# Gate weights on GpSimd, a re-cut front and end, new orders, and products of constants in rounds 3 to 6

## What was changed

Seven things are changed together.

- The cast of the indices and the two gate weights of each tile go from VectorE to GpSimd.
- The pieces of the experts' second bias (`bias_pieces`) are made two steps a round in rounds 1 to 4 instead of in one run in round 6, and `b2` travels with another block of weights. The clearing of `Vb` is cut into four.
- Keys and values of tile 0 are made one round earlier, and VectorE and TensorE begin with 5 products of zeros.
- In groups 3 to 6 TensorE makes 2 products of constants after `turn_x` and 3 after `query`.
- Out inputs: 9 groups instead of 8, up to two a round; the shares of five of the seven other groups are multiplied in the rounds as well. The last round is 78 instead of 79.
- `TAIL` has 18 parts instead of 17, four of them added by VectorE.
- The order of operations is new on all four engines, with new lags for some and a new `USES`.

```diff
-NW = 8
-TAIL = [("dve", 0, 2), ("pe", 32, 4), ("pool", 2, 4), ("pe", 36, 4), ("pool", 6, 4), ...
+TAIL = [("dve", 0, 2), ("pe", 36, 4), ("pool", 2, 4), ("pe", 40, 4), ("pool", 6, 4), ("pe", 44, 4), ("dve", 30, 2), ...
+NW, EARLY = 9, 5
+WARM = 5
+KEEP = 7
-FIRST, LAST = 0, NT + 16
+LAST_STEP = NT + L3 - 1 + LAG["sB"]
+FIRST, LAST = 0, NT + 15
...
 # TensorE
             def keys_values(i):
                 t = i - LAG["kv"]
-                if not on(t):
+                if t == 0 or not -1 <= t < NT:
                     return
                 b = bank(i, "kv")
+                t = max(t, 0)
...
+            def keep_busy(j, count):
+                if not 3 <= j < KEEP:
+                    return
+                e.wait_ge(sig("bo0"), 1)
+                for _ in range(count):
+                    e.matmul(lstm[:, 256:384], ident, ident, start=True, stop=True, skip_group_check=True)
...
             def turn_x(i):
...
+                keep_busy(j, 2)
             def query(i):
...
+                keep_busy(j, 3)
...
+            def out_inputs(i, u):
+                g = 2 * (i - LAST_STEP + 6) + u
+                if not 0 <= g < NW + EARLY:
+                    return
+                if g >= NW:
+                    inputs_share(g - NW)
+                    return
+                b = bank(i, f"wx{u}")
...
+            e.wait_ge(sig("zeros"), 1)
+            for n in range(WARM):
+                e.matmul(lstm[:, 0:256], acc[:, 0, :], acc[:, :, :], start=True, stop=True)
...
             for i in range(FIRST, LAST):
+                turn_e(i, 0)
+                experts(i, 1)
                 step(i, 1)
+                turn_e(i, 3)
                 gate(i)
-                turn_e(i, 2)
                 turn_w(i)
                 turn_r(i)
-                out_inputs(i)
+                turn_e(i, 2)
                 hidden(i, 0)
-                turn_e(i, 1)
+                out_inputs(i, 0)
                 scores(i)
                 hidden(i, 1)
                 cell_inputs(i)
-                expert_bias(i)
+                turn_e(i, 1)
                 keys_values(i)
                 step(i, 0)
                 values(i)
+                query(i)
+                expert_bias(i)
+                out_inputs(i, 1)
                 experts(i, 0)
-                turn_e(i, 3)
                 turn_x(i)
-                turn_e(i, 0)
-                experts(i, 1)
                 project(i)
-                query(i)
...
-            for m in range(1, 5):
-                inputs_share(m)
             e.wait_ge(sig("cU"), 1)
...
 # VectorE
-            def gate_float(i):
...
-                e.tensor_copy(tif[:, t % 2, :], tix[:, t % 2, 0:2]).then_inc(sig("tif"), 1)
-            def gate_weights(i):
...
-                for n, w in ((0, wa), (1, wb)):
-                    m = e.scalar_tensor_tensor(w[:, s, :], iota, tif[:, s, n:n + 1],
-                                               top[:, s, n:n + 1].to_broadcast([P, 8]), ALU.is_equal, ALU.mult)
...
-                if i == FIRST + 6:
-                    bias_pieces()
+                if FIRST + 1 <= i < FIRST + 5:
+                    bias_pieces(2 * (i - FIRST) - 2)
+                    bias_pieces(2 * (i - FIRST) - 1)
...
+            for adder, lo, n in TAIL:
+                if adder == "dve":
+                    e.tensor_tensor(cx[:, lo:lo + n, :], cx[:, lo:lo + n, :],
+                                    ENDS[6][:, 0:128].unsqueeze(1).to_broadcast([P, n, 128]),
+                                    ALU.add).then_inc(sig("pre_dve"), 1)
...
 # GpSimd, gate_sum
-                e.wait_ge(sig("wab"), t + 1)
+                e.wait_ge(sig("tix"), t + 1)
+                e.tensor_copy(tif[:, s, :], tix[:, s, 0:2]).then_inc(sig("tif"), 1)
+                e.wait_ge(sig("tif"), t + 1)
+                e.tensor_scalar(wa[:, s, :], iota, tif[:, s, 0:1], top[:, s, 0:1], ALU.is_equal, ALU.mult)
+                e.tensor_scalar(wb[:, s, :], iota, tif[:, s, 1:2], top[:, s, 1:2], ALU.is_equal,
+                                ALU.mult).then_inc(sig("wab"), 1)
...
-                if i == FIRST + 6:
-                    e.memset(Vb[:, 0, :, :, :, :, :], 0.0).then_inc(sig("cleared"), 1)
+                if FIRST + 6 <= i < FIRST + 10:
+                    e.memset(Vb[:, 0, i - FIRST - 6, :, :, :, :], 0.0).then_inc(sig("cleared"), 1)
```

More of the change, by code:

```diff
@@ L23 @@
 PIECES = 72
-NW = 8
-TAIL = [("dve", 0, 2), ("pe", 32, 4), ("pool", 2, 4), ("pe", 36, 4), ("pool", 6, 4), ("pe", 40, 4), ("pool", 10, 4),
-        ("pe", 44, 4), ("pool", 14, 4), ("pe", 48, 4), ("pool", 18, 4), ("pe", 52, 4), ("pool", 22, 4),
-        ("pe", 56, 4), ("pool", 26, 4), ("pe", 60, 4), ("pool", 30, 2)]
+TAIL = [("dve", 0, 2), ("pe", 36, 4), ("pool", 2, 4), ("pe", 40, 4), ("pool", 6, 4), ("pe", 44, 4), ("dve", 30, 2),
+        ("pool", 10, 4), ("pe", 48, 4), ("pool", 14, 4), ("dve", 32, 2), ("pe", 52, 4), ("pool", 18, 4),
+        ("pe", 56, 4), ("pool", 22, 4), ("pe", 60, 4), ("pool", 26, 4), ("dve", 34, 2)]
+SIDE = [k for k, part in enumerate(TAIL) if part[0] != "pe"]
+MINE = [k for k, part in enumerate(TAIL) if part[0] == "pe"]
+NW, EARLY = 9, 5
+WARM = 5
+KEEP = 7
 WK, WK1, WV, WV1 = range(4)
@@ L33 @@
 BQ, BK, B1, BF, BI, BC, CI = 0, 1, 2, 10, 11, 12, 13
-WIDTHS = [512, 161, 528, 1024, 1152, 256, 1152]
+WIDTHS = [512, 161, 656, 1024, 1024, 256, 1152]
 L1, L2, L3 = 5, 8, 13
-LAG = {"sB": 2, "gate": 1, "e2": 4, "turnw": 2, "rt": 4, "wx": 3, "h0": 2, "e1": 3, "S": 2, "h1": 2,
[8 rows of a table removed]
+LAG = {"e0": 4, "y1": 3, "sB": 2, "e3": 4, "gate": 1, "turnw": 2, "rt": 4, "e2": 4, "h0": 2, "wx0": 3,
[8 rows of a table added]
 OFF = (0, L1, L2, L3)
-FIRST, LAST = 0, NT + 16
+LAST_STEP = NT + L3 - 1 + LAG["sB"]
+FIRST, LAST = 0, NT + 15
 SPAN = {"C": (0, NT), "N": (0, NT + L3), "A": (0, NT + L2), "F": (L1, NT), "Z": (L3, NT),
-        "W": (NT + L3 - NW, NW)}
-USES = [("gate", "sc", 1, "F", 1, 1), ("e2", "ET2", 4, "A", 1, 1), ("turnw", "weT", 2, "F", 1, 1),
[7 rows of a table removed]
+        "W0": (LAST_STEP - 6 - LAG["wx0"], (NW + 1) // 2), "W1": (LAST_STEP - 6 - LAG["wx1"], NW // 2)}
+USES = [("e0", "ET0", 4, "A", 1, 1), ("y1", "xm", 3, "F", 1, 1), ("e3", "ET3", 4, "A", 1, 1),
[7 rows of a table added]
 PLACE = {u[0]: k for k, u in enumerate(USES)}
@@ L103, in build @@
         w1 = wgt[3][:, :].rearrange("p (e d) -> p e d", e=E)
-        w2 = wgt[4][:, 0:1024].rearrange("p (e d) -> p e d", e=E)
-        b2 = wgt[4][0:PIECES, 1024:1152]
+        w2 = wgt[4][:, :].rearrange("p (e d) -> p e d", e=E)
+        b2 = wgt[2][0:PIECES, 528:656]
         wq1 = wgt[5][:, 0:128]
@@ L116, in build @@
         mv = sb("mv", [P, 2, 4, 2])
+        half = sb("half", [P, 4])
         ones = sb("ones", [P, 8])
+        nm = sb("nm", [P, 2, 4])
         ve = sb("ve", [P, 2, 4])
-        nm = sb("nm", [P, 2, 4])
         mr = sb("mr", [P, 2, 4])
@@ L185, in bank_of, with end_bank @@
             return banks[(len(USES) * (j + LAG["S" if name[0] == "S" else name]) + PLACE[name]) % 7]
+        last = bank_of("turnx", NT + L3 - 1)
+        ENDS = [b for b in banks[0:7] if b is not last] + [last, lstm]
+        def end_bank(k):
+            return ENDS[MINE.index(k) % EARLY] if k in MINE else ENDS[5 + 2 * (SIDE.index(k) % 2)]
         def sync_program(e):
@@ L433, in out_inputs, with inputs_share, cell_share @@
                                  skip_group_check=True)
-                m.then_inc(sig("wx"), 1)
+                m.then_inc(sig(f"wx{u}"), 1)
+            def inputs_share(m):
+                lo = TAIL[MINE[m]][1]
+                if m == 0:
+                    for name, reader, _, chain, step, first in USES:
+                        if name != "turnx":
+                            e.wait_ge(sig(reader), step * (SPAN[chain][1] - 1) + first)
+                if m >= EARLY:
+                    e.wait_ge(sig("out"), MINE[m - EARLY] + 1)
+                e.wait_ge(sig("xT"), lo + 4 + L3)
+                for n in range(4):
+                    e.matmul(end_bank(MINE[m])[:, 128 * n:128 * n + 128], cx[:, lo + n, :], wT[:, WX, :], start=(n == 0),
+                             stop=False, skip_group_check=True)
+            def cell_share(m):
+                e.matmul(end_bank(MINE[m])[:, :].rearrange("p (t d) -> p t d", t=4), ident,
+                         cU[:, :].unsqueeze(1).to_broadcast([P, 4, 128]), start=False, stop=True,
+                         skip_group_check=True).then_inc(sig("pre_pe"), 1)
             def cell_inputs(i):
@@ L461, in step @@
                 m.then_inc(sig("z"), 1)
[L464 to L478, removed]
+            e.wait_ge(sig("zeros"), 1)
+            for n in range(WARM):
+                e.matmul(lstm[:, 0:256], acc[:, 0, :], acc[:, :, :], start=True, stop=True)
             e.wait_ge(sig("in_w1"), 16)
             for i in range(FIRST, LAST):
-                if i == FIRST + 1:
+                if i == FIRST + 2:
                     project_bias()
+                turn_e(i, 0)
```

(165 more changed lines are left out.)

20 lines of the change are left out of this document (removed), and 30 rows, old and new, of tables (LAG, USES).

## The computation

```python
x = x + L0_xattn(layernorm(x), ctx, ctx, ...)      # 16 heads of 8, softmax(q k / sqrt(8)) v, with biases
x = x + L0_ffn(layernorm(x), ...)                  # 8 experts, the two best by gate score:
    scores = xf @ W_gate + b_gate
    topk_val, topk_idx = top_k(scores, 2)
    w = einsum('nk,nke->ne', topk_val, one_hot(topk_idx, 8))
    h = relu(einsum('nd,edh->neh', xf, W1) + b1)
    y = einsum('neh,ehd->ned', h, W2) + b2
    out = einsum('ned,ne->nd', y, w)
x = x + L1_xattn(layernorm(x), ctx, ctx, ...)      # again 16 heads of 8, no biases
x = x + L1_ffn(layernorm(x), ...)                  # a cell over the sequence, then the outputs:
    ft = sigmoid(xt @ wf.T + c @ uf.T + bf); it = sigmoid(xt @ wi.T + c @ ui.T + bi)
    gt = tanh(xt @ wc.T + c @ uc.T + bc); c = ft * c + it * gt
    h = tanh(einsum('tbi,oi->tbo', x, wo) + c_final @ uo.T + bo)
```

## Baseline

| | |
|---|---|
| time, median of 3 executions | 869.86 us |
| time of the profiled execution | 869.94 us |
| its span | 868.2 us |
| TensorE matmul busy | 836.5 us (96%) |
| TensorE weight loads busy | 745.8 us (86%) |
| VectorE busy | 789.6 us (91%) |
| ScalarE busy | 782.3 us (90%) |
| GpSimd busy | 624.0 us (72%) |
| mean granted clock of TensorE | 0.991 |

### Profiler output for the unedited kernel

One profiled execution on the slowest core, in us unless ns is written; L12 is line 12 of the kernel. 1 busy time (PEld: TensorE's weight loads), 2 busy tenths in 40 slices (PEclk: granted clock), 3 DMA queues, 4 the chain that ended last, 5 costly groups with the idle time before them and its releaser, 6 DMA issues. The chain is left out here.

```text
span 868.2 us, 41445 instructions
## 1 busy us (share of the span) xinstructions
PE 836.5 (96%) x15262; PEld 745.8 (86%) x15262; DVE 789.6 (91%) x2965; ACT 782.3 (90%) x2488; POOL 624.0 (72%) x1098
## 2 busy tenths in 40 slices
PE   5699999999999999999999999999999999999887
PEld 3488899999999999999999999999999999898765
DVE  4789999999999999999999999999999999999834
ACT  4699999999999999999999999999999999888754
POOL 4777887777877787777777777778777877766514
PEclk9999999999999999999999999999999999999999
DMA  9400000000000000000000000000000000000005
GB/s 337 165 3 2 3 3 4 3 4 3 3 3 3 3 3 4 3 3 4 3 4 3 3 4 3 3 4 3 4 3 3 3 3 4 3 4 2 3 2 194
DMA packets 6822, 17.68 MB, mean 20 GB/s; under 512 B 736, under 2 KB 2016, under 8 KB 6624
## 3 DMA queue, kind: packets, MB, share of 16 engines
q1 hardware_dynamic: 6336, 14.50, 4.4%
q10 hardware_dynamic: 288, 0.53, 0.2%
HBM read 10.84 MB, written 4.19 MB: 17 GB/s over the span
## 5 line engine op out<-in xcount | busy, mean ns | idle before, releaser
L1072 POOL TENSOR_TENSOR h<-Ex 128x512 f32<-128x512 f32 (+1 forms) x144 | 165.9, 1152 | 43.0 <-ACT Ex L613 42.4
L806 DVE TENSOR_REDUCE mx<-ps 128x8 f32<-128x512 f32 (+1 forms) x288 | 173.4, 623 | 14.5 <-PE ps L308 13.7
L820 DVE TENSOR_TENSOR Ex<-ps,mx 128x512 f32<-128x512 f32 (+1 forms) x288 | 172.7, 620 | 0.0
L323 PE MATMUL ps<-w,Ex 128*128 128x128 f32 x1024 | 164.0, 278 | 4.4 <-DVE Ex L820 2.9
L624 ACT ACTIVATE ET<-ps 128x512 f32<-128x512 f32 (+1 forms) x288 | 163.4, 567 | 1.2 <-PE ps L323 0.9
L613 ACT ACTIVATE Ex<-Ex 128x512 f32<-128x512 f32 (+1 forms) x288 | 164.4, 597 | 0.0
L1056 POOL TENSOR_TENSOR rs<-ve,half 128x4 f32<-128x4 f32 (+3 forms) x77 | 70.4, 914 | 128.5 <-DVE ve L796 125.8
L930 DVE SCALAR_TENSOR_TENSOR acc<-ps,we,acc 128x128 f32<-128x128 f32 x448 | 151.8, 339 | 6.0 <-PE ps L409 3.4
L662 ACT ACTIVATE hT<-ps,w 128x128 f32<-128x128 f32 x512 | 147.1, 382 | 3.4 <-PE ps L388 2.9
L388 PEld LDWEIGHTS ps<-xT,w 128*128 128x128 f32 x1024 | 124.2, 191 | 24.6 <-issue 24.6
L409 PE MATMUL ps<-w,hT 128*128 128x128 f32 x1024 | 141.8, 281 | 1.1 <-DVE Ex L820 1.0
(11 more groups left out here) (105 smaller groups left out, 1800.3 us busy)
## 6 DMA issues: line engine op xcount, KB each, us to landing
out_dram<-x SPq DMA_DIRECT2D x15, 256.0 KB, 2.7
cx<-ctx_dram SPq DMA_DIRECT2D x7, 512.0 KB, 12.7
x<-x_dram SPq DMA_DIRECT2D x7, 512.0 KB, 13.6
w<-weights_dram SPq DMA_DIRECT2D x2, 576.0 KB, 7.6
w<-weights_dram SPq DMA_DIRECT2D x1, 512.0 KB, 5.4
w<-weights_dram ACTq DMA_DIRECT2D x1, 264.0 KB, 3.7
w<-weights_dram ACTq DMA_DIRECT2D x1, 256.0 KB, 3.2
cx<-ctx_dram SPq DMA_DIRECT2D x1, 256.0 KB, 5.5
```

The costliest lines, as they stand in the source:

```text
L323: m = e.transpose(b[:, 128 * n:128 * n + 128], Ex[:, j % 2, r, 128 * n:128 * n + 128], ident)
L806: e.tensor_reduce(mx[:, j % 2, r, 4 * lo:4 * hi], b[:, 256 * lo:256 * hi].rearrange("p (j k) -> p j k", k=64), AX.X, ALU.max).then_inc(sig ...
L820: e.tensor_tensor(Ex[:, j % 2, r, 256 * lo:256 * hi].rearrange("p (j k) -> p j k", k=64), b[:, 256 * lo:256 * hi].rearrange("p (j k) -> p ...
L1072: e.tensor_tensor(u, v[:, :, :, 0:32], v[:, :, :, 32:64], ALU.add).then_inc(sig("half1"), 1)
```

## Timing with the edit

Faster: a run takes 1.7% less time than it did.

The changed kernel takes 853.57 us (median of 4 executions, 853.23 to 853.99) against 868.69 us on the same chip; the ratio is 0.9831, with a 95% interval of 0.9811 to 0.9851. That is about 15 us less. The profiled execution has a span of 851.4 us, where before it was 868.2 us. These two executions lie 16.7 us apart, 1.6 us more than the medians: the profiled one before is the longest of its four (869.94 us), the one after the shortest (853.23 us).

What follows compares the result with a forecast made beforehand. The prediction took TensorE to set the pace in the filled rounds, busy 259.82 of 260 us. It summed 869.9 - 3.5 - 3.3 + 1.5 - 4.5 + 2 = 862.1, shaded to 861.5 us; range 854 to 869 us.

Steps and rivals of the forecast that it cites:

- the front: First rounds, to about 50 us: 3.5 us off for a wait, 3.3 us off for half clock, 1.5 us charged for products.
- a shade of 0.6: Draining rounds: shorter stretches of half clock take the summed 862.1 us down to 861.5 us.
- the same number of products each round keeps the middle as it is: Filled rounds: TensorE sets the pace with unchanged products, so no gain; new orders could move it either way.
- What the prediction said of VectorE: Filled rounds: moving two gate operations and the cast to GpSimd frees an engine nobody waits for long; nothing expected.
- its way to the other side: Filled rounds: new order costs TensorE 0.2 us in each of some 60, 12 us, ending about 873 us; slower had chance 0.10.
- The stall in the front: 35 to 40 us: TensorE waits 3.68 us for reciprocals behind VectorE's bias pieces; cutting these into pairs takes 3.5 us off.
- The dip goes too: Two slices after 40 us: TensorE's reduced clock (0.51 and 0.80) disappears if the wait goes and products keep it busy, 3.3 us.
- The added products keep TensorE at work: Early rounds with a fairly empty TensorE: 20 added products as a condition for full clock, charged 1.5 us.
- The first tanh comes some 6 us sooner: End: spreading the output input shares leaves two groups behind the last step, so tanh starts some 6 us sooner.
- Of the 6 us about 4.5 remain: End: VectorE's adds then bind, 18 parts with three additions ahead, so about 4.5 us of gain are kept.
- 2 us back: Draining rounds: five to six groups moved there find only part of their room idle, costing 2 us.

Runs made afterwards that it cites:

- three moves: Kernel before, TensorE only: gate product after four transposes, other transposes ahead of hidden products, expert bias product behind the attention values; 864.16 us against 867.90.

## Afterwards

### Why the prediction was right about the direction and wrong about the size

The prediction said faster, 861.5 us with a range of 854 to 869; the kernel took 853.57 us. It forecast 8.4 us of gain and got 15.1. No single cause makes the outcome. Three parts make 11.2 us of it, each shown by a kernel that has it or lacks it alone. They are the input shares of five parts of the output multiplied in the rounds, three of them ahead of the last cell step (4.0 us; without that the changed kernel took 857.6), TensorE's order of blocks (3.7 us, shown by three moves in the kernel before), and the bias pieces no longer made in one run on VectorE (3.5 us). The parts were not tried together, and the rest, some 4 us, is in part open. By the two traces, whose spans are 16.7 us apart, the front brought 8.1 us where the prediction had 5.3, the filled rounds 4.8 where it had nothing, and the drain and the end together 3.8 where it had 2.5 and a shade of 0.6.

**The middle: "the same number of products each round keeps the middle as it is".** This step failed, and it was the largest miss: 4.8 us came from there, priced at nothing. What the prediction said of VectorE was right. The new place of the gate weights frees it, and with the weights put back on VectorE the changed kernel took 852.3 us, no more than with them on GpSimd. But the same products in another order take another time, though TensorE is busy 100% either way. Its busy time here includes gaps of 0.05 to 0.1 us at the borders between kinds of blocks: four transposes take 0.44 us from start to start ahead of products, and 0.53 us ahead of the 32-row products of the scores. Three moves on TensorE alone took the kernel before from 867.9 to 864.2 us and its median round from 12.28 to 12.20 us, the length that it has in the changed kernel (12.21). The prediction did say that the new orders could move the middle either way, but it priced them only as its way to the other side, at 0.2 us a round. One move alone, that of the gate product, brought nothing (868.1 us): it saved 0.08 us at its own place, and the transposes ahead of the scores then took 0.05 us longer. Read from the timelines, the move of the expert bias product brought the most, 0.09 us a round, and putting hidden products ahead of the scores cost some 0.04. Of the 4.8 us, the shorter median round makes 3.5 us over 49 rounds; the rest is that rounds longer than the median are rarer in the changed kernel, and what does that stays open.

The 8-column gate product shows one such border. It takes 0.25 us from its start to the next when transposes with four-byte weights follow, and 0.14 us when the bf16 product does. A product of 128 columns takes 0.22 us, so one with a 16th of its columns costs about as much. It loads 128 columns of weights, as that product does. That the load is what it waits for is an inference, and no run here isolates it. The Trainium skill, "TensorE: Matmul & The Clock Gate", section "LDWEIGHTS (loading the stationary operand)", says that the time of a weight load goes by its columns, not by its contraction length. No run here changes the one and keeps the other.

**The stall in the front** was found rightly: the reciprocals stood on VectorE behind the run of bias pieces. With that run put back alone the wait of 3.7 us was there again and the kernel took 857.1 us.

**"The dip goes too"**, 3.3 us, mis-sized a term. The price was TensorE's busy time times the missing clock. But in that stretch TensorE does not set the pace alone: with the run of bias pieces put back the round under half clock lost 1.1 us, not 3.3. Before, tiles 2 to 4 were 4.4 us further apart than after, and 3.7 of that is the wait, which leaves 0.7 for the dip. Half clock from 19 to 26 us, in the changed kernel without the 20 products of constants, went with an unchanged total.

**"The added products keep TensorE at work"** as a condition of that, and the charge of 1.5 us for them were both off. Without the 20 products of constants the time is 853.5 us, the same; their price is nought, and without them there is still no dip where the stall used to be. With them in place and the stall put back, the dip came back, so they did not hold the clock there.

**The rest of the front.** The front brought 8.1 us, the prediction had 5.3. Some 1.6 us seem to hang on the 5 products of zeros at the start, which the prediction did not price: without them too the kernel took 855.2 us. About 3 us (8.1 less 3.5 and 1.6) are not assigned. Keys and values of tile 0 a round earlier and the new orders of the other engines were not tried alone, and the start of tile 0 differs by up to 4 us from trace to trace (17.5 to 21.6 us). So the front's sum hides two errors of opposite sign: the dip was priced too high, and parts without a price made up for it and more.

**The end.** "The first tanh comes some 6 us sooner" held for the first part that TensorE adds: counted from the last product of the last cell step, 11.2 us became 4.6. "Of the 6 us about 4.5 remain", as VectorE's additions bind, failed. Those behind that tanh take 9.7 us before and 9.9 after, and the span ends 13.7 us after it before and 13.8 after, so all was kept, 6.6 us. "2 us back" in the draining rounds was nearly right at 2.8 us. The prediction laid it to groups moved there; the five early shares are not the reason, as without them the last step came only 0.4 us sooner. The two groups a round of out inputs and the longer lags are left, and were not told apart. The clock seems to weigh more here than the 0.6 us that the prediction had for shorter dips in the drain. With the five shares late TensorE ran at half clock for 7 us around and behind the last cell step, and a share took 1.92 us instead of 1.05. The kernel before had half clock there for 3.4 us, and the changed kernel has none.

### What to carry to other kernels

An engine that shows 100% busy need not have reached its floor: compare the starts of its blocks, and try the order of kinds of blocks. Judge an order by the length of the whole round and not by one border, since a gap closed at one place can open at another. Price a stretch at half clock by what sets the pace in it: little where a chain through other engines does (1.1 us for 6.8 us of it here), nearly the full factor where products are waited for (1.92 us for 1.05). Work that is independent of a serial chain belongs in the chain's waits. Here it cost at most 0.4 us there, and with it the clock stayed up for what came behind.

### What the runs showed of the hardware

Half clock in the first 30 us moved between kernels that barely differ there: 10.3 to 13.7 and 17.1 to 20.5 us in the changed kernel, 19.3 to 26.1 us without the constants, and 15.3 to 18.8 us with the gate weights on VectorE. The clock that the profile shows took only two levels, 0.5 and 1.0. This agrees with the Trainium skill, "TensorE: Matmul & The Clock Gate", section "What's actually happening", which has the clock at either 1.2 or 2.4 GHz and its changes varying from run to run. Each kernel here has one trace, so this case doesn't tell what varies by kernel from what varies by run.

Some filled rounds are longer than the median without a wait on any semaphore: two of 47 before (up to 0.4 us longer), ten with the three moves on TensorE (up to 0.75 us), and one in the changed kernel (0.26 us). In the round from 303 us before, the attention values (L353) are cut by such a hole:

```profile
306.71 0.88 PE L353 MATMUL ps<-ET,Vb 128*32 128x64 f32 x48
307.76 0.43 PE L353 MATMUL ps<-ET,Vb 128*32 128x64 f32 x16 [0.17 <-issue]
```

What makes these holes stays open.
